# Cross-attention and mixture of experts on one core: expert tiles in two pipelines, fewer of them inside attention's slots

### What is the reference?

```python
# x, ctx: (32, 128, 128) float32
h = layernorm(x)
Pn = rmsnorm(ctx, input_norm_w); k, v = Pn @ Wk.T, Pn @ Wv.T
for _ in range(3):
    q = rmsnorm(h, slot_norm_w) @ Wq.T
    attn = softmax(q @ k.T * D ** -0.5, axis=-2)       # over the queries
    attn = attn / (attn.sum(-1) + 1e-6)
    h = gru_cell(attn @ v, h, ...)
x = x + h
xt = layernorm(x).reshape(4096, 128)
logits = xt @ Wg                                       # 8 experts, the best 2 of each token
# each (token, choice) gets a place in its expert's rows; w1, w2: the two gates, normalised
h = gelu(xe @ W1 + b1)                                 # 128 -> 512 per expert
ye = h @ W2 + b2                                       # 512 -> 128
out = x + ye[idx1, pos1] * (w1 * keep1) + ye[idx2, pos2] * (w2 * keep2)
```

### What was edited?

Where tile steps stand, and how a phase of tiles is run.

Before, a tile step interleaved halves of the second layer of tile j with halves of the first layer of tile j + 1 and turned the rows of tile j + 2; the pipeline ran on from one phase into the next. After, a tile step runs the whole first layer of tile j + 1, turns the rows of tile j + 3 and runs the whole second layer of tile j, and never reaches past its phase's last tile; each phase has a beginning of its own. Two tile steps stand in slots instead of five; scatters are dealt to other slots; the second plan is made before step 6 and its table written before step 7; some steps of attention stand in another order within their slot on every engine.

```diff
-        STEPS = {30: [0], 31: [1, 2], 32: [3, 4]}
+        STEPS = {31: [0], 32: [1]}
+        FIRST_SLOT = 30
+        PLAN_AT, SPREAD_AT, WRITE_AT = (max(at_, STEPS_DONE) for at_ in (6, 6, 7))
...
-        for slot, count in {19: 4, 20: 3, 21: 3, 22: 3, 23: 3, 24: 3, 25: 3, 26: 3, 27: 1, 28: 3,
-                29: 3, 30: 4, 31: 8, 32: 20}.items():
+        for slot, counts in {19: (0, 4), 20: (0, 3), 21: (0, 1), 22: (2, 3), 24: (3, 3), 25: (0, 3),
+                27: (0, 4), 28: (0, 3), 29: (0, 3), 30: (0, 8), 31: (0, 4), 32: (0, 20)}.items():
...
 TensorE
+            def begin_tiles(k):
+                j = PHASE_FIRST[k]
+                turn_rows(j)
+                turn_rows(j + 1)
+                first_layer(j)
+                turn_rows(j + 2)
             def tile_step(j):
-                second_layer(j, 0)
-                if j + 1 < TILES:
-                    first_layer(j + 1, 0)
-                if j + 2 < TILES:
-                    turn_rows(j + 2)
-                second_layer(j, 1)
-                if j + 1 < TILES:
-                    first_layer(j + 1, 1)
+                end = PHASE_TILES[phase_of(j)]
+                if j + 1 < end:
+                    first_layer(j + 1)
+                if j + 3 < end:
+                    turn_rows(j + 3)
+                second_layer(j)
...
             for j in range(STEPS_DONE, TILES):
-                for k in range(1, PHASES):
-                    if j + 2 == max(PHASE_FIRST[k], STEPS_DONE + 2):
-                        spread_facts(k, lane_bank[k])
+                if j == SPREAD_AT:
+                    spread_facts(LAST, lane_bank[LAST])
+                if j == PHASE_FIRST[LAST]:
+                    begin_tiles(LAST)
                 tile_step(j)
...
 ScalarE
             def tile_step(j):
-                if j + 1 < TILES:
+                if j + 1 < end:
                     gelu(j + 1, 0)
-                if j + 2 < TILES:
-                    split_rows(j + 2)
-                if j + 1 < TILES:
+                if j + 3 < end:
+                    split_rows(j + 3)
+                if j + 1 < end:
                     gelu(j + 1, 1)
...
 VectorE
+            def begin_tiles(k):
+                j = PHASE_FIRST[k]
+                split_w1(j)
+                low_rows(j)
+                low_rows(j + 1)
+                split_w1(j + 1)
+                copy_w2(j)
+                destinations(j)
+                low_rows(j + 2)
             def tile_step(j):
-                if j + 2 < TILES:
+                end = PHASE_TILES[phase_of(j)]
+                if j > PHASE_FIRST[phase_of(j)]:
+                    copy_results(j - 1)
+                if j + 2 < end:
                     split_w1(j + 2)
-                if j + 1 < TILES:
+                if j + 1 < end:
                     copy_w2(j + 1)
-                copy_results(j)
-                if j + 2 < TILES:
-                    low_rows(j + 2)
-                if j + 1 < TILES:
                     destinations(j + 1)
+                if j + 3 < end:
+                    low_rows(j + 3)
+                if j == end - 1:
+                    copy_results(j)
...
+                if slot == TABLE_SLOT:
+                    plan_tiles(0)
+                    write_table(0, lane_bank[TABLE_LANE])
                 if "low_u" in now:
                     low_u(*now["low_u"])
...
-                if slot == TABLE_SLOT:
-                    plan_tiles(0)
-                    write_table(0, lane_bank[TABLE_LANE])
...
             for j in range(STEPS_DONE, TILES):
-                for k in range(1, PHASES):
-                    if j == max(PHASE_FIRST[k] - 2, STEPS_DONE):
-                        plan_tiles(k)
-                        write_table(k, lane_bank[k])
+                if j == PLAN_AT:
+                    plan_tiles(LAST)
+                if j == WRITE_AT:
+                    write_table(LAST, lane_bank[LAST])
+                if j == PHASE_FIRST[LAST]:
+                    begin_tiles(LAST)
                 tile_step(j)
```

More of the change, by code:

```diff
@@ L276, in xattn_moe_kernel @@
         CYCLE, LEAD_IN = 13, 3
-        SLOTS = LEAD_IN + CYCLE * ROUNDS + LANES
+        SLOTS = LEAD_IN + CYCLE * ROUNDS + LANES + 2
         UNITS = LANES * ROUNDS * ITERS
@@ L288, in xattn_moe_kernel @@
                   {"measure": -8, "root_x": -6, "square_c": -8, "mean_c": -8, "root_c": -8, "norm_c": -3,
-                "turn_c": -3, "copy_c": -3, "norm_x": -3, "root_0": -2, "kq": -2, "copy_kq": -2, "v": -2,
+                "turn_c": -3, "copy_c": -3, "norm_x": -3, "root_0": -1, "kq": -2, "copy_kq": -2, "v": -2,
                 "copy_v": -2, "turn_x": -1, "copy_x": -1}]
-        AFTER = [{"turn_h": 0, "add_x": 0, "measure_2": 1, "root_2": 2, "shift": 3, "norm_2": 3, "pay": 3,
-                "turn_2": 3, "copy_2": 3, "logits": 3, "choose": 4, "count": 4, "place": 4},
+        AFTER = [{"turn_h": 0, "add_x": 0, "measure_2": 1, "root_2": 2, "shift": 3, "norm_2": 3, "pay": 4,
+                "turn_2": 3, "copy_2": 3, "logits": 3, "choose": 3, "count": 4, "place": 4},
                  {"turn_h": 0, "add_x": 0, "measure_2": 0, "root_2": 0, "norm_2": 1, "pay": 1, "turn_2": 1,
@@ L315, in xattn_moe_kernel @@
         TABLE_SLOT, TABLE_LANE = LEAD_IN + CYCLE + 9, 2
-        STEPS = {30: [0], 31: [1, 2], 32: [3, 4]}
+        STEPS = {31: [0], 32: [1]}
         STEPS_DONE = sum(len(steps) for steps in STEPS.values())
+        FIRST_SLOT = 30
+        PLAN_AT, SPREAD_AT, WRITE_AT = (max(at_, STEPS_DONE) for at_ in (6, 6, 7))
         SENDS = {}
         sent = 0
-        for slot, count in {19: 4, 20: 3, 21: 3, 22: 3, 23: 3, 24: 3, 25: 3, 26: 3, 27: 1, 28: 3,
-                29: 3, 30: 4, 31: 8, 32: 20}.items():
-            pairs = [(k // (TOP * GB), k % (TOP * GB)) for k in range(sent, sent + count)]
-            SENDS[slot] = (pairs, [])
-            sent += count
+        for slot, counts in {19: (0, 4), 20: (0, 3), 21: (0, 1), 22: (2, 3), 24: (3, 3), 25: (0, 3),
+                27: (0, 4), 28: (0, 3), 29: (0, 3), 30: (0, 8), 31: (0, 4), 32: (0, 20)}.items():
+            SENDS[slot] = []
+            for count in counts:
+                SENDS[slot].append([(k // (TOP * GB), k % (TOP * GB)) for k in range(sent, sent + count)])
+                sent += count
         def phase_of(j):
@@ L610, in turn_rows, with first_layer @@
                 last.then_inc(s_xp, 1)
[L612 to L615, removed]
+            def first_layer(j):
+                pe.wait_ge(s_wlo, j + 1)
+                pe.wait_ge(s_xlo, j + 1)
+                for half in range(2):
+                    if j == 0:
+                        pe.wait_ge(s_tz if half else s_tr, UNITS)
+                    else:
+                        pe.wait_ge(s_ge, 2 * (j - 1) + half + 1)
+                    for c in range(2 * half, 2 * half + 2):
+                        at, cols = ROWS * (c % 2), slice(P * c, P * c + P)
+                        out = bank_hid[half][:, at:at + ROWS]
+                        pe.matmul(out, w1_hi[j % 2][:, cols], x_hi[j % 2][:, :], start=True, stop=False)
+                        pe.matmul(out, w1_lo[j % 2][:, cols], x_hi[j % 2][:, :], start=False, stop=False)
+                        last = pe.matmul(out, w1_hi[j % 2][:, cols], x_lo[j % 2][:, :], start=False, stop=True)
+                    last.then_inc(s_hp, 1)
@@ L616, in first_layer, with second_layer @@
+            def second_layer(j):
+                pe.wait_ge(s_w2, j + 1)
                 if j == 0:
-                    pe.wait_ge(s_tz if half else s_tr, UNITS)
+                    pe.wait_ge(s_npre, UNITS)
                 else:
[L619 to L643, removed]
@@ L645, in tile_step @@
-            def tile_step(j):
-                second_layer(j, 0)
-                if j + 1 < TILES:
-                    first_layer(j + 1, 0)
-                if j + 2 < TILES:
-                    turn_rows(j + 2)
-                second_layer(j, 1)
-                if j + 1 < TILES:
-                    first_layer(j + 1, 1)
+                    pe.wait_ge(s_ye, j)
+                for half in range(2):
+                    pe.wait_ge(s_ge, 2 * j + half + 1)
+                    for i in range(2):
+                        for c in range(2 * half, 2 * half + 2):
+                            last = pe.matmul(bank_out[:, i * D:(i + 1) * D], hidden[j % 2][:, c, P * i:P * i + P],
+                                             w2_now[j % 2][:, c * D:(c + 1) * D], start=(i == 0 and c == 0),
+                                             stop=(c == FC - 1),
+                                             skip_group_check=True)
@@ L656, in spread_facts @@
+                last.then_inc(s_yp, 1)
+            def begin_tiles(k):
[4 more added lines that the diff above has]
+                turn_rows(j + 2)
+            def tile_step(j):
+                end = PHASE_TILES[phase_of(j)]
[4 more added lines that the diff above has]
+                second_layer(j)
             def spread_facts(k, bank):
```

(109 more changed lines are left out.)

### What did one profiled run look like?

How to read it: one execution, slowest core, us unless ns; L and a number is a source line. 1 busy time by engine, 2 the same in 40 slices (tenths; PEclk the granted TensorE clock), 3 DMA queues, 4 the chain that set the end, 5 groups by cost and what they waited for, 6 DMA issues and landing times.

```text
span 488.1 us, 8941 instructions
## 1 busy us (share of the span) xinstructions
PE 396.2 (81%) x2624; PEld 348.3 (71%) x2624; DVE 345.8 (71%) x1151; ACT 249.1 (51%) x673; POOL 296.1 (61%) x313
## 2 busy tenths in 40 slices
PE   1869999999997987899697747884598989998880
PEld 1658777777876866787586536883598889998870
DVE  5665777878897889866658785775176666669846
ACT  3637686765755765475355323332156545454430
POOL 5623566867427498779576762677777454554451
PEclk9989999999998999899788957796699999999995
DMA  8999986000000000000000021211322222362444
GB/s 240 319 358 350 368 321 218 0 1 2 0 2 0 2 22 23 24 16 24 16 18 11 27 66 29 62 44 56 92 85 84 67 62 72 114 203 60 118 137 129
DMA packets 43488, 46.89 MB, mean 96 GB/s; under 512 B 5270, under 2 KB 30873, under 8 KB 43440
## 3 DMA queue, kind: packets, MB, share of 16 engines
q1 hardware_dynamic: 30576, 20.98, 15.4%
q10 hardware_dynamic: 8320, 16.91, 9.8%
q0 software_dynamic: 4544, 8.44, 5.3%
HBM read 18.87 MB, written 28.34 MB: 97 GB/s over the span
## 4 chain that ended last, share of the span: by engine, by line
PE 54%; DVE 19%; issue 10%; POOL 7%; ACT 5%; DMA 3%; DVEq 1%; SPq 1%; POOLq 0%; ACTq 0%
PE bank_xn L638 14%; PE lane_bank L455 5%; POOL expert_in L1460 4%; PE lane_bank L508 3%; PE lane_bank L499 3%; PE lane_bank L523 2%; PE bank_r L623 2%; PE bank_r L624 2%; PE bank_r L625 2%; PE bank_hn L609 2%; PE bank_r L460 2%; PE lane_bank L480 2%; PE lane_bank L582 1%; ACT prob L818 1%; PE bank_r L461 1%
## 5 line engine op out<-in xcount | busy, mean ns | idle before, releaser
L638 PE MATMUL bank_xn<-hn,tz_all 128*128 128x128 f32 x624 | 89.2, 289 | 8.2 <-DVE results L1249 5.8
L1535 POOL DMA_INDIRECT expert_rows<-results,dest x62 | 63.3, 1021 | 50.5 <-DVE dest L1242 38.0
L638 PEld LDWEIGHTS bank_xn<-hn,tz_all 128*128 128x128 f32 x624 | 79.9, 200 | 13.9 <-issue 9.0
L1460 POOL DMA_INDIRECT expert_in<-pay,slot_u x64 | 66.6, 1040 | 17.7 <-issue 17.4
L1481 POOL TENSOR_TENSOR prob<-prob,zinv 128x512 f32<-128x512 f32 x24 | 30.4, 1269 | 57.0 <-DVE zinv L1052 56.9
L859 ACT ACTIVATE tz_all<-bank_r,b_now 128x256 f32<-128x256 f32 x78 | 32.8, 471 | 61.2 <-PE bank_r L625 61.2
L859 ACT ACTIVATE tz_all<-bank_z,b_now 128x256 f32<-128x256 f32 x78 | 32.8, 471 | 29.5 <-PE bank_z L625 29.5
L455 PE MATMUL lane_bank<-ident,work 128*128 128x128 f32 x240 | 40.3, 297 | 8.0 <-DVE work L1044 4.2
L1486 POOL TENSOR_TENSOR hn<-hT,tr 128x512 f32<-128x512 f32 x24 | 30.6, 1274 | 20.3 <-ACT tr L808 20.3
L455 PEld LDWEIGHTS lane_bank<-ident,work 128*128 128x128 f32 x240 | 28.7, 150 | 16.5 <-DVE work L1063 8.6
L804 ACT ACTIVATE hn<-bank_hn,bias_hn 128x512 f32<-128x512 f32 x24 | 16.5, 687 | 42.9 <-PE bank_hn L462 42.9
(11 more groups left out here) (222 smaller groups left out, 1210.9 us busy)
## 6 DMA issues: line engine op xcount, KB each, us to landing
expert_in<-blank ACTq DMA_DIRECT2D x8, 2064.0 KB, 13.8
rows<-expert_in SPq DMA_DIRECT2D x39, 129.0 KB, 2.1
x<-in_x SPq DMA_DIRECT2D x8, 256.0 KB, 10.9
c_in<-in_ctx SPq DMA_DIRECT2D x8, 256.0 KB, 8.9
w_sb<-in_W SPq DMA_DIRECT2D x1, 2048.0 KB, 9.3
v<-expert_rows SPq DMA_DIRECT2D x8, 256.0 KB, 3.7
c_in<-expert_rows SPq DMA_DIRECT2D x8, 256.0 KB, 4.4
out<-x SPq DMA_DIRECT2D x8, 256.0 KB, 3.9
```

Of the source, the lines that this page charges most:

```text
L638: last = pe.matmul(bank_out[:, i * D:(i + 1) * D], hidden[j % 2][:, c, P * i:P * i + P], w2_now[j % 2][:, c * D:(c + 1) * D], start=(i == ...
L1460: pool.indirect_dma_start(xe_dram, bass.IndirectOffsetOnAxis(ap=slot_u[g][:, i:i + 1], axis=0), pay[l][c][:, b, :], None, bounds_check=E * ...
L1535: pool.indirect_dma_start(y_dram, bass.IndirectOffsetOnAxis(ap=dest_of(j)[:, i:i + 1], axis=0), results_of(j)[:, i, :], None, bounds_check ...
```

### How fast was the old version?

| what | value |
|---|---|
| time, median of 3 runs | 490.95 us (489.93 to 491.81) |
| the profiled execution's own time | 489.84 us |
| its span | 488.1 us |
| mean granted TensorE clock | 0.923 |
| PE busy | 396.2 us (81%) |
| DVE busy | 345.8 us (71%) |
| POOL busy | 296.1 us (61%) |
| ACT busy | 249.1 us (51%) |
| chain that ended last: PE, DVE, issue, POOL | 54%, 19%, 10%, 7% |

### Did it help?

Change in run time: -4.4%.

| | before | after |
|---|---|---|
| median | 490.44 us (488.1 to 491.81, 4 runs) | 468.51 us (467.48 to 470.41, 4 runs) |
| ratio after to before | | 0.9562 (95%: 0.9513 to 0.9611) |
| profiled execution, span | 489.84, 488.1 us | 468.46, 466.7 us |
| mean granted TensorE clock | 0.923 | 0.939 |

The change is 21.9 us faster by the medians, more than twice the 8.95 us that were forecast from 490.95, and outside the range. The work is the same: 8,941 instructions in either execution.

A forecast was written before the change was run, and what follows sets the result against it. GpSimd's last 20 sends and PE's wait for rows, then PE, were taken as the bounds; -7.5 - 2 + 2.5 - 3 = -10 us, with +1 us for attention's order, gave 482 us, range 473 to 491.

The forecast's parts named there:

- Attention's order: Attention's slots: moving the plan ahead of the update's low part and shuffling small steps costs +1 us, uncertain by 4.
- Results copied a layer ahead: Steady stretch of the second phase: copying results a whole first layer early takes half of a 5.8 us wait, -3 us.
- The passage between the phases: Between phases: -7.5 us of waiting for rows, -2 us by a clock that falls less, +2.5 us for phase two's start.
- The last send: GpSimd's last 20 pair scatters before phase two: they should end near 335 us instead of 343.
- The wait of 8.2 us for rows: Tile 6's step, where PE waits for phase two's first rows: most of it comes back, say 7.5 us.
- the new start of the pipeline: Phase two's beginning: turn, split, low part and GELU in series cost about 2.5 us of new time.
- fewer tile steps ahead of the last payload: Attention's slots: two steps fewer ahead of the last payload save 7 us at full clock, up to 10 at the lower.
- The combines do not get shorter: Window 440 to 460 us: it stays as it is, since DVE is busy for 19.04 of 20 us.
- The forecast of faster: Whole kernel: faster by over 0.5% has chance 0.78, within 0.5% 0.10, slower 0.12.
- The route by which the time would have ended on the other side: Some 30 slots each lose 0.4 us by later releasers on DVE or ACT, 12 us in all, ending at 493 us.
- the 2 us that the prediction gave it in the passage: Passage between the phases: perhaps 2 us gained by a clock that falls less.

### Why was the prediction wrong?

Two gains of like size make the result, and the prediction's sum had one of them with the wrong sign and the other at less than half its size. The reordering of attention's small steps, put alone into the kernel before, took it from 491.73 to 479.07 us (ratio 0.9735, 0.9698 to 0.9773). The tile part adds the rest down to 0.9562: 8.5 us by the ratios, 11.0 by the spans (477.7 to 466.7). Most of that is a shorter tile in the second phase. Before, the second layer of nearly every tile waited until VectorE had copied the last tile's results; in the steady tiles this cost 0.23 us and no view listed it as a wait. After, a whole first layer covers the copy.

- **Attention's order, taken as +1 us, uncertain by 4: this step failed, and cost the most.** It was treated as noise. The last softmax weighing starts 7.1 us earlier, and later steps keep it. Counted along the 24 weighings, the kernel after is 1.5 us ahead at the second (37.63 instead of 39.11), 2.3 at the ninth (96.65, 98.96), 4.4 at the eighteenth (193.14, 197.53) and 7.7 at the twentieth (211.59, 219.28). At the start TensorE turns the context before x; in the steady slots ScalarE's squares come 0.18 us sooner each; and the largest single step, 3.3 us, falls where the choice of experts no longer stands in the slot that needs it. There the trace of before did show a wait that the prediction had no term for. PE's waits before, from 172 to 206 us:

```profile
PE lane_bank L593 <- issue: 4.1, 2, 2.4
```

  With the choice alone put back, TensorE waits there again, the last weighing is 2.9 us later and the kernel takes 470.17 us instead of 468.51. Putting TensorE's order back gave 472.26 us, putting the other engines' back 475.25: both seem to count, and neither size is known to better than some 3 us.
- **Results copied a layer ahead, taken as -3 us beside a steady tile of 3.64 us that stays: the mechanism was right, the size failed.** The prediction priced this by the 5.8 us of waits that the view listed and read the 19.97 of 20 us busy as a floor. From tile 8's to tile 38's second layer it takes 117.1 us before and 108.1 after (8.9 us, 7.1 with the same work on both sides). The listed waits from 350 us on, GELU's among them, went from 7.1 to 4.9 us only. The rest is in the steady tiles: 3.67 us before, 3.44 after, with the same 30 matmuls. The timelines of DVE and of PE before:

```profile
402.63 0.42 DVE L1249 TENSOR_TENSOR results<-bank_xn,b_all 128x256 f32<-128x256 f32 x1 [0.59 <-PE bank_xn L638]
```

```profile
402.68 0.28 PE L623 MATMUL bank_z<-h_hi,u_hi 128*128 128x256 f32 x1
402.80 0.28 PE L624 MATMUL bank_z<-h_hi,u_lo 128*128 128x256 f32 x1
402.92 0.28 PE L625 MATMUL bank_z<-h_lo,u_hi 128*128 128x256 f32 x1
403.20 0.35 PE L638 MATMUL bank_xn<-hn,tz_all 128*128 128x128 f32 x1
```

  and after:

```profile
381.50 0.42 DVE L1264 TENSOR_TENSOR results<-bank_xn,b_all 128x256 f32<-128x256 f32 x1 [0.76 <-PE bank_xn L641]
```

```profile
382.39 0.28 PE L627 MATMUL bank_z<-h_hi,u_lo 128*128 128x256 f32 x1
382.51 0.28 PE L628 MATMUL bank_z<-h_lo,u_hi 128*128 128x256 f32 x1
382.63 0.38 PE L612 MATMUL bank_hn<-ident,rows 128*128 128x128 f32 x2
382.85 1.95 PE L641 MATMUL bank_xn<-hn,tz_all 128*128 128x128 f32 x16
384.55 0.36 PE L626 MATMUL bank_r<-h_hi,u_hi 128*128 128x256 f32 x1
384.75 0.28 PE L627 MATMUL bank_r<-h_hi,u_lo 128*128 128x256 f32 x1
```

  Read the starts. First-layer products (f32r) follow each other every 0.12 us, but before, the second layer starts 0.28 us after the last of them, and that is 0.15 us after the copy's end at 403.05. Its products after the late first one come 0.07 us late besides (0.88 us instead of 0.81 to the next first-layer start), 0.23 us in all. In 30 of the 31 tiles of the second phase it starts 0.14 or 0.15 us after that end. In 24 of the 31 the gap is too short for the view to call it idle: a matmul is drawn 0.28 us long, so 0.28 us from start to start looks busy. After, the copy ends at 381.92 and the second layer starts at 382.85, with nothing to wait for.
  A rival reading is that TensorE loses the time by going from products of f32r, the number format of the first layer's split operands, to the f32 products of the second layer and back, twice per tile before and once after. The traces speak against it. Where no copy is awaited, an f32 product follows an f32r one directly after 0.12 us. First the kernel after, then the kernel before, in the half of the second layer that no copy holds up:

```profile
444.58 0.28 PE L628 MATMUL bank_z<-h_lo,u_hi 128*128 128x256 f32 x1
444.70 1.95 PE L641 MATMUL bank_xn<-hn,tz_all 128*128 128x128 f32 x16
```

```profile
469.92 0.28 PE L625 MATMUL bank_r<-h_lo,u_hi 128*128 128x256 f32 x1
470.04 1.05 PE L638 MATMUL bank_xn<-hn,tz_all 128*128 128x128 f32 x8
470.85 0.36 PE L623 MATMUL bank_z<-h_hi,u_hi 128*128 128x256 f32 x1
471.05 0.28 PE L624 MATMUL bank_z<-h_hi,u_lo 128*128 128x256 f32 x1
```

  The way back is free too: 16 f32 products and one f32r product take 1.90 us from start to start (382.85 to 384.75), 8 and one take 1.01 (470.04 to 471.05), so an f32 product takes 0.11 us and the f32r one behind them the usual 0.12. With TensorE's halves put back and only half a first layer as cover, rows still three ahead, the steady tile went back to 3.63 us, the second layer started 0.10 us after the copy's end in every steady tile, and the kernel took 488.95 us.
- **The passage between the phases, taken as -7.5 - 2 + 2.5 = -7 us: about the right size, in part by luck.** From the last weighing to tile 8's second layer it gained 5.3 us, 7.2 with the work that now stands ahead of it. Of this, 2.7 us came already with attention's part alone, which the prediction did not count here. The last send ended at 327.7 us, where 335 was forecast, but it ended at 333.0 with attention's part alone. The wait of 8.2 us for rows is gone, and the new start of the pipeline costs two waits, 3.4 us together, where 2.5 was forecast. But the prediction put the gain down to fewer tile steps ahead of the last payload. With five steps in slots again the last payload came 4.6 us later, TensorE waited 2.0 us for rows, and the kernel took 469.01 us, the same. What seems to free TensorE is that it finishes the first phase's tiles before it asks for the second phase's first rows, where before that turn stood in the middle of tile 6's step. No run changed this alone. A wait of 3.7 us for the first phase's split weights, which no term named, is gone as well.
- **The combines do not get shorter: right.** Those tiles take 4.36 us before and after, with VectorE 18.55 of 20 us busy.

The forecast of faster was right. The range was missed because it held 4 us of uncertainty for attention's order and none for the tile. The route by which the time would have ended on the other side, 0.4 us lost in each of some 30 slots, did not come about.

The granted clock moved with the waits: its mean is 0.96 up to the last weighing before and 0.98 after, 0.76 and 0.79 from there to tile 8's second layer, and 1.00 from there to tile 38's in both. An estimate from the means of the whole span, 0.923 and 0.939, with 1 for 2.4 GHz and 0.5 for 1.2 GHz, is some 75 us at the lower level before and 57 after. So a part of the gains in attention and in the passage may be the clock's; the 2 us that the prediction gave it in the passage were not measured by themselves. The shorter tile owes nothing to it. The Trainium skill, "TensorE: Matmul & The Clock Gate", Part 1, says that the gate goes by how busy the engine has been recently. The trace agrees so far: from 253.43 to 290 us after the mean is 0.72, with TensorE busy for 22.05 of 36.57 us, and from 350 to 400 it is 1.00 with 48.32 of 50.

### What carries over to other kernels?

An engine that the profile shows as full may still wait in every step. Compare its start-to-start intervals, and where one is longer than its neighbours, look for the end of the instruction whose semaphore it waits for: a constant distance from that end, tile after tile, is a wait. Test a suspected cost of the instruction itself, such as a change of data type, at a place where it occurs without the wait. A copy that the next matmul waits for wants enough independent matmuls in front of it: here half a first layer (0.72 us) was 0.16 us too short and a whole one with the turn behind it left some 0.8 us to spare, and more is wanted where another engine's burst can get ahead of the copy. A reordering of small steps is not noise: tenths of a microsecond in several slots and one wait of 4 us added up to as much as the largest wait listed.

### What did the hardware show unexpectedly?

- On TensorE a change from f32r to f32 products and back costs no time that shows: 0.12 us from start to start on the way out, 0.12 on the way back, the same as between f32r products.
- TensorE counts as 19.97 of 20 us busy with a wait in every tile: matmuls drawn 0.28 us long and started every 0.12 us hide a gap of up to 0.16 us. The number of matmuls in a window (165 against 176) shows it.
- From the end of VectorE's copy to the start of the matmul that waits for it, it took 0.14 or 0.15 us in the kernel before and about 0.10 in the kernels whose code has the waits of the second layer in another order. Why they differ is open.
- GpSimd's indirect sends start 1.27 to 1.46 us apart when sent back to back, and the last 20 take 25.9 us before and 25.7 after.
